# Moved loads, gathers and norm applications in a two-layer kernel on one core

### What is the reference?

```python
def _layernorm(x): return (x - mean(x)) / sqrt(var(x) + 1e-5)
xn = _layernorm(x)                      # x: (8, 512, 128)
# layer 0
z, x_ssm, Bm, Cm, dt = split(layernorm(xn, ni_w, ni_b) @ in_proj_w.T)
y = selective_scan(x_ssm, -exp(A_log), Bm, Cm, dt) + x_ssm * Dparam
y = layernorm(y * silu(z), ln_w, ln_b) @ out_proj_w.T
y = layernorm(clip(y, -10, 10), no_w, no_b)
x = x + y + moe_top2_of_8(xn) + shared_expert(xn)
# layer 1
xn = _layernorm(x)
q, k, v = xn @ Wq.T + bq, xn @ Wk.T + bk, xn @ Wv.T + bv       # 16 heads of 8
p = softmax(q @ k.T / sqrt(8) * mix_of_decays(abs(t - s)))
x = x + (p @ v) @ Wo.T + bo + dense_moe_top2_of_8(xn)
```

### Which lines change?

Stage one's loads are reordered and counted on three semaphores (`wts`, `wts_2`, `wts_b`) by first use, x is loaded as batch 0, batch 1 and the rest, and the increment of `spilled` comes first. Two mask rows are loaded with each batch's spill of q and k. GpSimd issues the first gathers of stage three ahead of its other work, and clears and fills `vpad` in stage three, not four. The aggregation of y's statistics goes into the steps of stage two. ScalarE applies the norms of y and of x in stage three, as scale times input plus a bias that VectorE makes, and copies v; v's bias is carried through the output projection into the expert bias rows (`eb`).

```diff
@@ -327,32 +328,36 @@
...
                 x1v = x1[:].rearrange("p (b t) d -> p b t d", b=NB)
+                sp.sem_inc(spilled, 16)
                 sp.dma_start(x1v[:, 0], x_v[:, 0]).then_inc(x_first, 16)
-
-                sp.dma_start(dp[:], ins["decay_params"]).then_inc(wts_m, 16)
-                sp.dma_start(mix[:], ins["mix_weights"]).then_inc(wts_m, 16)
...
                 sp.dma_start(ni[:, 1:2], ins["ni_b"].rearrange("(p a) -> p a", a=1)).then_inc(wts, 16)
+                sp.dma_start(w_bcd[:], ins["in_wT"][:, 2 * DI:]).then_inc(wts, 16)
                 sp.dma_start(w_zx[:], ins["in_wT"][:, 0:2 * DI]).then_inc(wts, 16)
-                sp.dma_start(w_bcd[:], ins["in_wT"][:, 2 * DI:]).then_inc(wts, 16)
-                for j in range(2):
-                    sp.dma_start(w_bb[:, j], ins["in_wT"][:, 2 * DI:2 * DI + NS]).then_inc(wts, 16)
-                    sp.dma_start(w_cc[:, j], ins["in_wT"][:, 2 * DI + NS:2 * DI + 2 * NS]).then_inc(wts, 16)
                 for j, n in enumerate(("A_log", "dt_bias", "Dparam")):
...
                 sp.dma_start(router_w[:], ins["router_wT"]).then_inc(wts, 16)
-                sp.dma_start(router_b[:], row_on_all(ins["experts_bias"], E)).then_inc(wts, 16)
-                sp.dma_start(e_base[:], row_on_all(ins["e_base"], E)).then_inc(wts, 16)
-                sp.dma_start(e_rows[:], ins["e_rows"]).then_inc(wts, 16)
-                sp.dma_start(in_block[:], ins["in_block"]).then_inc(wts, 16)
+
+                sp.dma_start(dp[:], ins["decay_params"]).then_inc(wts_m, 16)
+                sp.dma_start(mix[:], ins["mix_weights"]).then_inc(wts_m, 16)
+                sp.dma_start(x1v[:, 1], x_v[:, 1]).then_inc(x_second, 16)
+
+                for j in range(2):
+                    sp.dma_start(w_bb[:, j], ins["in_wT"][:, 2 * DI:2 * DI + NS]).then_inc(wts_2, 16)
+                    sp.dma_start(w_cc[:, j], ins["in_wT"][:, 2 * DI + NS:2 * DI + 2 * NS]).then_inc(wts_2, 16)
+                sp.dma_start(router_b[:], row_on_all(ins["experts_bias"], E)).then_inc(wts_2, 16)
+                sp.dma_start(e_base[:], row_on_all(ins["e_base"], E)).then_inc(wts_2, 16)
+                sp.dma_start(in_block[:], ins["in_block"]).then_inc(wts_2, 16)
+                sp.dma_start(x1v[:, 2:], x_v[:, 2:]).then_inc(x_rest, 16)
+
+                sp.dma_start(e_rows[:], ins["e_rows"]).then_inc(wts_b, 16)
                 for h in range(NH):
...
                     d_h = ins["Dparam"]
-                    sp.dma_start(dst, bass.AP(tensor=d_h.tensor, offset=d_h.offset + h, ap=[[0, HD], [1, 1]])).then_inc(wts, 16)
-                sp.dma_start(step_no[:].rearrange("p a i -> p (a i)"), row_on_all(ins["step_no"], 2 * STEPS_R)).then_inc(wts, 16)
-                sp.dma_start(x1v[:, 1:], x_v[:, 1:]).then_inc(x_rest, 16)
+                    sp.dma_start(dst, bass.AP(tensor=d_h.tensor, offset=d_h.offset + h, ap=[[0, HD], [1, 1]])).then_inc(wts_b, 16)
+                sp.dma_start(step_no[:].rearrange("p a i -> p (a i)"), row_on_all(ins["step_no"], 2 * STEPS_R)).then_inc(wts_b, 16)
@@ -374,14 +379,13 @@
...
                 load(bqk[:, 1:2], ins["bk"])
-                load(bv_row[:], row_on_all(ins["bv"], DM))
+                load(bv_col[:], ins["bv"].rearrange("(p a) -> p a", a=1))
                 load(eb[E:E + 1], ins["bo"].rearrange("(a d) -> a d", a=1))
...
-                sp.sem_inc(spilled, 16)
                 for b in range(NB):
@@ -732,6 +737,7 @@
...
                     dve.wait_ge(rt_ps, b + 1)
+                    dve.wait_ge(wts_2, 16 * 7)
                     chosen = rep_all[:, b * NT:(b + 1) * NT]
@@ -852,8 +858,8 @@
...
                 dve.wait_ge(consts, 3)
-                dve.wait_ge(x_rest, 16)
                 for b in range(NB - 1):
+                    dve.wait_ge(x_rest if b else x_second, 16)
                     both_halves(b, b + 1)
@@ -1253,7 +1260,10 @@
...
                         dve.sem_inc(gap, 1)
-                        own.did(nc.vector.bn_stats(y_bn[:, t - 1], y_all[:, t - 1]))
+                        nc.vector.bn_stats(y_bn[:, t - 1], y_all[:, t - 1]).then_inc(bn_ok, 1)
+                    if k % 3 == 1 and 1 <= t <= TT:
+                        dve.wait_ge(bn_ok, t)
+                        own.did(nc.vector.bn_aggr(y_mv[:, t - 1], y_bn[:, t - 1]))
                 for k in range(STEPS - 3, STEPS):
@@ -1282,12 +1294,18 @@
...
+        def padded_values(b):
+
+            for hh in range(4):
+                i = nc.gpsimd.tensor_copy(
+                    vpad[:, b % 2].rearrange("p k (j a) c -> p k j a c", a=4)[:, :, :, hh, hh % 2 * 16:hh % 2 * 16 + AD],
+                    v_all[:, b * NT:(b + 1) * NT].rearrange("p k (j a d) -> p k j a d", a=4, d=AD)[:, :, :, hh])
+            i.then_inc(vp_ok, 1)
+
         with ExitStack() as work:
@@ -1311,15 +1332,14 @@
...
                 sp.wait_ge(mirrored, 32)
-                for h in range(AH):
-                    src = bass.AP(tensor=mirror_d.tensor, offset=mirror_d.offset + h * 2 * S,
-                                  ap=[[1, P], [1, MW]])
-                    sp.dma_start(mask[:, h], src).then_inc(mask_in, 16)
-
                 sp.sem_inc(C["kept"], 16)
...
                     sp.wait_ge(C["qk_ok"], 6 * b + 6)
+                    for h in (2 * b, 2 * b + 1):
+                        src = bass.AP(tensor=mirror_d.tensor, offset=mirror_d.offset + h * 2 * S,
+                                      ap=[[1, P], [1, MW]])
+                        sp.dma_start(mask[:, h], src).then_inc(mask_in, 16)
                     for dst, j, slots in ((q_d, 0, 5), (k_d, 1, 3)):
@@ -1357,15 +1377,29 @@
...
+                fetched(0)
                 nc.gpsimd.tensor_scalar(minus_b[:], ident[:], -1.0, None, ALU.mult).then_inc(C["minus_ok"], 1)
-                for b in range(NB):
+                nc.gpsimd.memset(bv_last[:], 0.0).then_inc(C["bv_ok"], 1)
+                pool.wait_ge(C["bv_ok"], 1)
+                pool.wait_ge(wts_c, 16 * WTS_C)
+                nc.gpsimd.tensor_copy(bv_last[:, E:E + 1], bv_col[:]).then_inc(C["bv_ok"], 1)
+                for b in range(1, NB):
                     fetched(b)
+                nc.gpsimd.memset(vpad[:], 0.0).then_inc(vp_own, 1)
+                pool.wait_ge(vp_own, 1)
+                for a in range(2):
+                    for hp in range(2):
+                        of_sums = vpad[:, a].rearrange("p k (j a) c -> p (k j) a c", a=2)
+                        nc.gpsimd.memset(of_sums[:, :, hp, hp * 16 + AD:hp * 16 + 2 * AD], 1.0).then_inc(vp_own, 1)
+                pool.wait_ge(vp_own, 5)
+                pool.wait_ge(C["v_ok"], 1)
+                padded_values(0)
...
-                    pe.wait_ge(C["yn_ok"], b + 1)
+                    pe.wait_ge(C["yn_ok"], NT * b + NT)
                     if b >= 2:
@@ -1384,6 +1418,8 @@
...
                     out_proj(0)
+                    pe.wait_ge(C["bv_ok"], 2)
+                    pe.matmul(banks[0][0:E + 1, 0:DM], bv_last[:], w_att[:], start=True, stop=True).then_inc(C["bv_ps"], 1)
@@ -1454,6 +1490,18 @@
...
+                def y_apply(b):
+                    for t in range(NT):
+                        at = b * NT + t
+                        nc.scalar.activation(yn[:, t], y_all[:, at], ACT.Identity, scale=y_mv[:, at, 1:2],
+                                             bias=y_nb[:, at:at + 1]).then_inc(C["yn_ok"], 1)
+
+                def x_apply(b):
+                    act.wait_ge(C["nb_ok"], b + 2)
+                    for t in range(NT):
+                        nc.scalar.activation(x2n[:, t], x1[:, b * NT + t], ACT.Identity, scale=nmx.rstd[:, t:t + 1],
+                                             bias=x_nb[:, t:t + 1]).then_inc(C["x2_ok"], 1)
+
                 o_rsqrt = lambda b: rsqrt_by_exp(nc, act, own, nmo, C["vo"], C["ro"], b + 1)
@@ -1462,9 +1510,13 @@
...
                     nc.scalar.activation(y_rs[:, 2], y_rs[:, 1], ACT.Exp, scale=-0.5).then_inc(C["ry"], 1)
+                    act.wait_ge(C["nb_ok"], 1)
+                    y_apply(0)
                     y_turned(0)
+                    y_apply(1)
                     o_rsqrt(0)
                     x_rsqrt(0)
+                    x_apply(0)
@@ -1486,11 +1538,16 @@
...
                     part_of_qk(b, 1)
+                    act.wait_ge(C["v_ps"], b + 1)
+                    nc.scalar.copy(v_all[:, b * NT:(b + 1) * NT].rearrange("p t d -> p (t d)"), banks[7][:]).then_inc(C["v_ok"], 1)
                     act.wait_ge(C["gwT_ps"], b + 1)
...
                     part_of_qk(b, 2)
+                    if nxt2 is not None:
+                        y_apply(nxt2)
                     if nxt is not None:
                         x_rsqrt(nxt)
+                        x_apply(nxt)
@@ -1504,26 +1561,13 @@
...
-                    dve.sem_inc(gap, 1)
-                    for t in range(TT):
-                        i = own_y.did(nc.vector.bn_aggr(y_mv[:, t], y_bn[:, t]))
-                    own_y.after(i)
```

(89 more changed lines are left out.)

### What did one profiled run look like?

The page is one execution under the profiler, slowest core; times in us unless marked ns, Lnnn a source line. Parts: engine busy times, 40 slices in busy tenths (PEclk is TensorE's granted clock), DMA queues, the critical chain, the costliest instruction groups (busy, mean ns, idle before and its releaser), DMA issues. The chain is left out here.

```text
span 1235.2 us, 27363 instructions
## 1 busy us (share of the span) xinstructions
PE 1077.5 (87%) x8141; PEld 742.9 (60%) x8141; DVE 1010.2 (82%) x3433; ACT 727.5 (59%) x1465; POOL 292.1 (24%) x755
## 2 busy tenths in 40 slices
PE   2789999978999965768777699999999999999997
PEld 1667777758966644444443366666666666666665
DVE  4577777767876656988898699999999999999996
ACT  1344444432355531322222499999999999999996
POOL 0344434342000015222310222222212122222221
PEclk9799898998999985997899899999999999999999
DMA  6311111111022236132211111111111111111110
GB/s 189 91 45 46 44 44 44 44 46 44 14 78 80 81 117 225 52 103 73 58 45 34 35 40 40 42 37 36 45 38 49 40 48 38 43 38 43 36 48 10
DMA packets 79266, 71.18 MB, mean 58 GB/s; under 512 B 11753, under 2 KB 72706, under 8 KB 79122
## 3 DMA queue, kind: packets, MB, share of 16 engines
q1 hardware_dynamic: 74626, 59.99, 15.5%
q0 software_dynamic: 4496, 9.45, 2.5%
HBM read 42.53 MB, written 26.87 MB: 56 GB/s over the span
## 5 line engine op out<-in xcount | busy, mean ns | idle before, releaser
L1813 ACT ACTIVATE pr<-sm,nmx 128x512 f32<-128x512 f32 x512 | 355.7, 720 | 39.8 <-POOL nmx L1875 35.2
L1826 DVE CUSTOM_DVE_ANT_0 sm<-bank,mask 128x512 f32<-128x512 f32 x512 | 340.8, 684 | 35.8 <-PE bank L1763 24.1
L1782 PE MATMUL bank<-ident,pr 128*128 128x128 f32 x2048 | 319.5, 278 | 12.9 <-ACT pr L1813 8.2
L1782 PEld LDWEIGHTS bank<-ident,pr 128*128 128x128 f32 x2048 | 235.4, 141 | 122.9 <-issue 86.3
L1875 POOL TENSOR_SCALAR nmx<-mx 128x1 f32<-128x1 f32 x512 | 107.0, 209 | 409.3 <-DVE mx L1826 337.7
L1763 PE MATMUL bank<-kx,qx 72*128 72x512 bf16 x512 | 196.3, 384 | 3.0 <-PEq L1285 3.0
L1834 DVE COPY y_all<-bank 128x512 f32<-128x512 f32 x256 | 175.6, 686 | 1.4 <-PE bank L1782 1.4
L1795 ACT COPY y_all<-bank 128x512 f32<-128x512 f32 x256 | 146.5, 572 | 7.1 <-PE bank L1782 5.9
L1725 PE MATMUL bank<-y_all,vpad 128*32 128x256 f32 x2048 | 136.8, 385 | 0.9 <-DVE y_all L1834 0.9
L1392 PE MATMUL bank<-ew,x2T 128*128 128x512 f32 x128 | 76.3, 740 | 21.5 <-DVEq L1591 21.5
L1725 PEld LDWEIGHTS bank<-y_all,vpad 128*32 128x32 f32 x2048 | 53.7, 109 | 63.1 <-issue 40.0
(11 more groups left out here) (287 smaller groups left out, 1650.8 us busy)
## 6 DMA issues: line engine op xcount, KB each, us to landing
qx<-q_d SPq DMA_DIRECT2D x128, 72.0 KB
kx<-k_d SPq DMA_DIRECT2D x128, 72.0 KB
mask<-mirror_d SPq DMA_DIRECT2D x16, 448.0 KB, 11.1
q_d<-parts SPq DMA_DIRECT2D x40, 128.0 KB, 2.4
xr<-xs_d SPq DMA_DIRECT2D x72, 64.0 KB, 1.8
ys_d<-yo SPq DMA_DIRECT2D x72, 64.0 KB, 1.7
xs_rows_d<-xs SPq DMA_DIRECT2D x8, 512.0 KB, 2.7
k_d<-parts SPq DMA_DIRECT2D x24, 128.0 KB, 2.4
```

The costliest lines, as they stand in the source:

```text
L1782: i = pe.transpose(bank_of(k)[:, kt * P:(kt + 1) * P], pr[:, k % 4, kt * P:(kt + 1) * P], ident[:])
L1813: nc.scalar.activation(pr[:, n % 4], sm[:, n % 4], ACT.Exp, bias=nmx[:, n % 4:n % 4 + 1]).then_inc(D["pr_ok"], 1)
L1826: nc.vector.tensor_tensor_reduce(sm[:, n % 4], banks[n % 3], mask[:, h, first:first + S], 1.0, -3e38, ALU.mult, ALU.max, mx[:, n % 4:n % 4 ...
```

### What were the times without the change?

| | us |
|---|---|
| median of 3 runs | 1242.28 |
| lowest, highest | 1241.80, 1242.48 |
| the profiled execution | 1237.0 |
| its span in the profile | 1235.2 |

### Did it help?

The kernel now needs 3.3% less time.

The changed kernel takes 1200.28 us (median of 4 runs, 1198.31 to 1201.66) against 1242.38 us (median of 4, 1241.80 to 1244.01) before: a ratio of 0.967, 95% interval 0.963 to 0.970. The forecast was 1203 us, 1194 to 1216.

What follows compares the result with a forecast made beforehand. Four stages in sequence, each bound by what ends last in it (VectorE in stage three): 17.7 + 15.4 + 3.8 + 3.8 = 40.7 us gained, about 1.7 us given back, so 1203 us; range 1194 to 1216 us.

Steps and rivals of the forecast that it cites:

- the 39.0 us forecast: Whole kernel: gains of 40.7 us over four terms, with about 1.7 us given back, ending at 1203 us.
- The start, forecast 17.7 us: Stage one: VectorE's 5.96 us wait for x and ScalarE's 11.73 us wait for SyncE's increment go, little more: 17.7 us.
- Stage three, forecast 15.4 us for seven batches: Stage three, bound by VectorE: work worth 3.2 us a batch leaves it, 2.2 us comes back as time, 15.4 us.
- the hand-back: Stage three: not all 3.2 us a batch returns, through a ScalarE hop before the gate's logits and VectorE awaiting TensorE's projection; 2.2 taken.
- The opening of stage three, forecast 3.8 us: Ahead of stage three's batch 0: 32 aggregations (2.2 us) and one application of y (1.6 us) leave the path.
- the 1.6 us for an application of y moved off VectorE: Ahead of stage three's batch 0: one application of y, four tiles, leaves the path, 1.6 us.
- Stage four's opening, forecast 3.8 us: Start of stage four: ScalarE's 3.84 us idle behind GpSimd's clearing of vpad goes, as that is done earlier.
- The 1.7 us given back for the last two mask rows: Just before stage four: loading the last two mask rows with the last batch's spill costs about 1.7 us.
- The slower end: Stage four, 495 us: TensorE's clock falls from 1.00 to 0.92, costing 43 us, ending near 1246 us; slower chance 0.03.

### Why the prediction came close, and where it missed

The main cause of the 42.1 us is shown: two waits at the start of stage one went, and work left VectorE in stage three. With the reordered loads alone the old kernel took 1222.7 us, 20.6 us less; with the norm applications and v's copy put back on VectorE the new kernel took 1217.8 us, 17.5 us more. By the medians the two make 38.1 of the 42.1 us. Part of that goes with the clock: between runs of nearly the same granted clock they are 17.6 and 11.6 us, together 29.2 of 36.9. The openings of stages three and four, 2.3 and 3.1 us by the trace, were not tried alone.

That the sum came so near is in part luck. Against the 36.3 us between the profiled spans, the 39.0 us forecast took too much for the start, which gave 3.07 us back, and for both openings (1.5 and 0.7 us); it left out the last batch of stage three (2.16 us) and took off 1.7 us for a cost that did not come.

**The start, forecast 17.7 us: right in mechanism and size, but some was given back.** The forecast added VectorE's wait for x (5.96 us) and ScalarE's wait for a semaphore increment that SyncE issued behind all its loads (11.73 us). The first copy out of PSUM moved from 37.40 to 20.10 us, 17.30 us; with the increment alone moved it stood at 25.66 us, right behind the wait for x, and the kernel took 13.0 us less. What stopped the gain at 17.3 us is the decay table that VectorE builds until about 18 us, as the forecast said.

The forecast had nothing given back, and in the profiled execution stage one then took 3.07 us longer. VectorE's and ScalarE's work there is the same (178.5 and 102.9 us busy before, 178.9 and 102.8 after), while TensorE's grew from 216.36 to 220.80 us at a granted clock of 0.90 instead of 0.92. Of it 2.96 us are in the seventh of the eight batches; the others differ by up to 1.74 us either way and cancel to 0.11. The windows of that batch and of the first, each from one copy of bcd to the next, before (columns: stretch, its length, busy us (instructions) of PE, PEld, DVE, ACT and POOL, granted clock, DMA share, GB/s; PEld is TensorE's weight loads):

```profile
37.40:67.87 30.47, 28.91 (x208) 22.32 (x208) 23.11 (x99) 13.14 (x42) 12.67 (x15) 0.88 0.19 62
220.98:245.99 25.01, 22.35 (x200) 18.66 (x200) 19.21 (x82) 12.60 (x42) 11.37 (x15) 1.00 0.15 49
```

after:

```profile
20.10:49.85 29.75, 27.35 (x208) 20.92 (x208) 23.13 (x99) 12.93 (x44) 12.59 (x15) 0.94 0.69 202
204.03:232.00 27.97, 25.70 (x201) 21.36 (x200) 20.36 (x86) 12.81 (x41) 12.66 (x15) 0.88 0.15 49
```

and the seventh batch of the changed kernel with only the mask rows of stage three put back, whose stage one is the changed kernel's:

```profile
205.48:230.47 24.99, 22.61 (x201) 18.65 (x200) 19.35 (x82) 12.56 (x41) 11.39 (x14) 1.00 0.15 49
```

One and the same code took 27.97 us for this batch at a granted clock of 0.88 and 24.99 at 1.00, so these 2.96 us go with the clock and not with the moved loads. The weight loads that now run beside the first batch are not it either: with the DMA engines 69% busy that batch took 29.75 us, less than before. The clock is not the whole of what was given back: with the mask rows put back all of stage one took 246.22 us at 0.92, still 1.79 us more than before at that clock. Why is open, and no run changed the clock alone.

**Stage three, forecast 15.4 us for seven batches: 15.16 us measured, but a step to it missed, and the sum was met by luck.** The forecast took 3.2 us a batch off VectorE and handed 1.0 back to a longer wait for TensorE. In fact VectorE's busy time in those batches fell by 17.05 us (163.33 to 146.28), 2.4 us a batch, and its idle time rose only from 26.3 to 28.1 us (189.60 and 174.40 less the busy time). By the rows of that stretch 21.9 us went off VectorE; what came in was the product for x's bias (1.1 us), a stalled copy (1.6 us, below) and eight additions that now fall inside the stretch (2.1 us). So the failed step is the hand-back, 7.0 us over the seven batches, all of it for waiting: the idle time grew by 1.8 us only, and 4.8 us came back as other work on VectorE. The waits that the forecast named did grow, before the gate's logits and before the output projection's result, while others shrank. Before, then after (line, operation, busy us, mean ns, idle before it and what ended that):

```profile
L1532 DVE TENSOR_SCALAR oc<-bank 128x512 f32<-128x512 f32 x7 | 4.8, 691 | 1.9 <-PE bank L1380 1.7
L144 DVE TENSOR_TENSOR rt_lg<-bank,gate_b 128x32 f32<-128x32 f32 x7 | 1.3, 192 | 5.4 <-PE bank L1412 4.5
```
```profile
L1576 DVE TENSOR_SCALAR oc<-bank 128x512 f32<-128x512 f32 x7 | 4.8, 692 | 3.6 <-PE bank L1414 3.6
L144 DVE TENSOR_TENSOR rt_lg<-bank,gate_b 128x32 f32<-128x32 f32 x7 | 1.3, 192 | 8.3 <-PE bank L1449 8.0
```

The wait for the gate's logits grew by 2.9 us, 0.4 a batch. That ScalarE's slower application costs no more there is read from the order of the work and not shown by a run: VectorE has expert additions to do meanwhile (16 of them took 4.46 us). Against the changed kernel with the applications and v's copy put back on VectorE, those batches had 17.4 us less VectorE work (163.66 to 146.28), took 13.4 us less (187.80 to 174.40) and so had 4.0 us more idle time, at a granted clock of 0.89 instead of 0.87. The last batch, which the sum left out, gave another 2.16 us.

**The opening of stage three, forecast 3.8 us: 2.31 us.** The 32 aggregations left (2.2 us). Stage two, where they went, grew by 0.82 us (173.92 to 174.74) at an unchanged clock of 0.98; that is no price of theirs, as it took 175.23 us in the kernel before with the loads of stage one moved, which has none of them there. The step that failed is the 1.6 us for an application of y moved off VectorE. The timeline of the changed kernel shows why: ScalarE's own applications stand on the path there.

```profile
445.28 2.08 ACT L1496 ACTIVATE yn<-y_all,y_nb,y_mv 128x256 f32<-128x256 f32 x4 [1.16 <-DVE y_nb L1570]
...
465.90 1.65 ACT L1502 ACTIVATE x2n<-x,x_nb,nmx_rstd 128x128 f32<-128x128 f32 x4 [1.14 <-DVE x_nb L1607]
```

Four tiles of y take 2.08 us there, on VectorE 1.53; four of x take 1.65 us against 1.11. With the applications back on VectorE the opening took 25.1 us, with them on ScalarE 25.3.

The page "ScalarE: Activation LUTs" of the Trainium skill, section "ACT is a hardware spline evaluator", puts an activation at 186 ns plus 0.833 ns an element, and about 93 ns more for each operand that is one value per partition. With two such operands that estimates 585 ns for 256 elements and 479 ns for 128; the trace agrees, with 588 and 484.

**Stage four's opening, forecast 3.8 us: 3.14 us.** GpSimd clears the padded v and fills it for the first batch in stage three now (the other fills stay in stage four). ScalarE's wait behind GpSimd fell from 3.84 to 0.69 us; the forecast had taken the whole wait.

**The 1.7 us given back for the last two mask rows, loaded just before stage four: nothing.** The rows and the spill of the last batch are issued by 658.2 us, and VectorE works until 660.8:

```profile
651.96 0.80 SPq L1342 DMA_DIRECT2D mask<-mirror_d  x2
...
654.02 6.77 DVE L1632 SCALAR_TENSOR_TENSOR x<-bank,gw,x 128x128 f32<-128x128 f32 x24 [1.30 <-PE bank L1428]
...
656.02 2.18 SPq L1345 DMA_DIRECT2D k_d<-parts  x3
...
661.19 1.28 ACT L1825 ACT_TABLE_LOAD   x1 [9.26 <-PEq L1305]
```

Stage four begins 0.40 us after VectorE's last addition ends (660.79). With all mask rows loaded at the start of stage three the kernel took 1198.99 us, no longer and no shorter beyond the spread.

**The slower end, a fall of TensorE's clock in stage four to the 0.92 of stage one: not seen.** Stage four kept 0.99 in both profiles and changed by 0.12 us behind its first exponential.

**What stays open.** The medians differ by 42.1 us and the spans by 36.3. The runs of the changed kernel were granted a mean clock of 0.946 to 0.952; seven runs of the kernel before, beside the experiments, 0.925 to 0.944. Its run at 0.944 took 1238.34 us, and the changed kernel's at 0.946 took 1201.45: 36.9 us, as the spans say. So some 5 us of the difference of medians go with the clock that the runs were granted, by one run each. Whether the change is why it was granted more was not tried.

### What carries over to other kernels?

A semaphore increment on an engine that issues loads is as late as the last issue ahead of it: in the kernel before, SyncE's last issue ended at 37.32 us and the copy that waited began at 37.40. So read in the timeline what ends the first long waits, and put increments and first-needed loads in front; here one moved line gave 13.0 us by the medians and 9.9 at a like clock. Where one engine sets the pace of a stage, most of the work moved off it can come back as time (here 13.4 of 17.4 us between two kernels that differ in this alone) as long as the slower engine does it behind other work of the first; at a stage's opening, where ScalarE's applications stood on the path, the same move gave nothing. Busy DMA engines alone were no reason to expect a gain from spreading transfers: 95% against 18% busy changed no stretch here. And before two kernels are compared to a per cent, look at the clock that their runs were granted: 42.1 us between the medians were 36.9 us at a like clock.

### What did the runs show of the hardware?

A small VectorE copy stood still while GpSimd cleared a tile. It copies 128 x 8 values and takes 0.16 to 0.17 us in the other batches of stage three; in one batch of the changed kernel it began inside GpSimd's clearing of the padded v:

```profile
593.86 3.53 POOL L1388 MEMSET vpad<- 128x4096 f32 x1
...
595.65 1.76 DVE L151 COPY rt_kill<-rt_m 128x8 f32<-128x8 f32 x1
```

The copy ends at 597.41 us, the clearing at 597.39. With the mask rows moved back it happened again: the clearing ran from 591.75 to 595.28 us, and the copy took from 593.50 to 595.32. The page "SBUF — State Buffer" of the Trainium skill, section "SBUF: two separate sides", says that VectorE and GpSimd share a pair of ports as an exclusive lock, which whichever starts first holds for its whole instruction, and that a copy of float32 within SBUF is of the kind that wants it. The trace agrees: the copy ends within 0.04 us of the clearing, in both kernels. VectorE's three operations ahead of it, an addition, the four row maxima and a subtraction, ran inside the first clearing at 0.19, 0.37 and 0.19 us, as in other batches.

The mean granted clock of one and the same kernel differed from run to run, from 0.925 to 0.944 in seven runs of the kernel before, and its time with it, from 1247.5 to 1238.34 us, if loosely: the two runs at 0.925 took 1243.32 and 1247.5 us. That is as large as some of the terms weighed here. Part of it is seen in stage three, whose code is the same in three of the profiles: it took 238.48 us at a granted clock of 0.84 in the kernel before, 242.10 at 0.80 with the increment moved and 243.72 at 0.78 with the loads moved, while stage four stood at 0.99 in all three (540.97, 541.07 and 541.95 us).
